# First attention of the second layer in products of 512 columns over shared keys, with both last outputs ahead of all turns

### What is the reference?

```python
def global_latent_attn(x, wq, w_kv_down, w_k_up, w_v_up, wo):
    q = split_heads(x @ wq, H)
    latent = x @ w_kv_down
    k = split_heads(latent @ w_k_up, KVH)
    v = split_heads(latent @ w_v_up, KVH)
    q, k = (rope(q, BASE_G), rope(k, BASE_G))
    q, k = (qk_norm(q), qk_norm(k))
    k, v = (repeat_kv(k), repeat_kv(v))
    i = jnp.arange(x.shape[1])
    causal = i[:, None] >= i[None, :]
    return merge_heads(sdpa(q, k, v, causal)) @ wo
x = hidden
x = x + global_latent_attn(rmsnorm(x, norm1_w), ...)
x = x + local_gqa_attn(rmsnorm(x, norm2_w), ...)
```

### What was edited?

A new function `attend_shared` takes the place of `attend` for this one call. Since the heads j share their keys over all groups, one product takes several groups' queries. There are three sets of scores of 4 products with 512 columns each: keys 0 to 127 with the 256 queries of groups 0 and 1; keys 128 to 255 with the last 128 queries of all four groups; keys 0 to 127 with the queries of groups 2 and 3. The exponentials have 2048, 2048 and twice 1024 elements a partition. Output products run for groups 0 and 1 together, then for groups 2 and 3 by query tile, both ahead of all turns. The first set waits for the queries of two groups in place of one; the third exponential goes to a tensor that held weights of the layer before.

```diff
--- before.py
+++ after.py
@@ -1516,6 +1516,148 @@
     return y
 
 
+def attend_shared(net, ready, scale, wo, dst, add):
+
+    w, PS = net.w, net.PS
+    mask = net.mask_bf["mask_kq"]
+    OUT, LAST_OUT, TURN, V_TURN, WO = 4, (5, 6), (7, 1), (0, 4), (2, 3)
+    early, late, low = net.big[:, 0:4, :], net.room[:, 0:HG * 512].rearrange("p (j c) -> p j c", j=HG), net.big[:, 4:8, :]
+    outT = net.tmps
+    y = PS[:, WO[0]:WO[0] + NT, 0:P]
+
+    def rows(j):
+        return slice(VW * j, VW * (j + 1))
+
+    def by_group(ap):
+        return ap.rearrange("p (g c) -> p g c", g=2)
+
+    with net.stage("shared", "scores_ready exp_ready out_ready out_read turned rec_ready scaled v_turned v_taken projected written stated") as (
+            block, scores_ready, exp_ready, out_ready, out_read, turned, rec_ready, scaled, v_turned, v_taken, projected, written, stated):
+        @block.tensor
+        def _(pe):
+            def when(name):
+                for sem, count in ready[name]:
+                    pe.wait_ge(sem, count)
+
+            def scores(base, k0, queries):
+                for j in range(HG):
+                    ins = pe.matmul(PS[:, base + j, :], net.kT[rows(j), 0, k0:k0 + P], queries(rows(j)), start=False, stop=True, skip_group_check=True)
+                ins.then_inc(scores_ready, 1)
+
+            def weigh(to, kt, j, rhs, start, stop):
+                at = (kt * HEADS + j) * (HD + 1)
+                return pe.matmul(to, net.vflat[:, at:at + VW], rhs, start=start, stop=stop, skip_group_check=True)
+
+            def first_outputs():
+                pe.wait_ge(exp_ready, 2)
+                for j in range(HG):
+                    weigh(PS[rows(j), OUT, :], 0, j, early[:, j, :], True, False)
+                for j in range(HG):
+                    ins = weigh(by_group(PS[rows(j), OUT, :])[:, :, P:TOK], 1, j, low[:, j, 0:TOK], False, True)
+                ins.then_inc(out_ready, 1)
+
+            def last_outputs(t):
+                if t:
+                    for j in range(HG):
+                        weigh(PS[rows(j), LAST_OUT[t], 0:TOK], 1, j, low[:, j, TOK:2 * TOK], True, False)
+                pe.wait_ge(exp_ready, 3 + t)
+                for j in range(HG):
+                    ins = weigh(PS[rows(j), LAST_OUT[t], 0:TOK], 0, j, by_group(late[:, j, :])[:, :, t * P:(t + 1) * P], t == 0, True)
+                ins.then_inc(out_ready, 1)
+
+            def turn_out(gs, t):
+                pe.wait_ge(out_read, 1 if gs[0] == 0 else 2 + t)
+                for g in gs:
+                    ins = pe.transpose(PS[:, TURN[t], g * P:(g + 1) * P], outT[:, g, t * P:(t + 1) * P], w["ident"][:])
+                return ins
+
+            def turn_heads(t):
+                pe.wait_ge(scaled, t + 1)
+                pe.transpose(PS[:, V_TURN[t], 0:P], net.V[:, t, :], w["ident"][:]).then_inc(v_turned, 1)
+
+            def project(t):
+                pe.wait_ge(v_taken, t + 1)
+                pe.matmul(PS[:, WO[t], 0:P], net.RT[:, t * P:(t + 1) * P], wo, start=True, stop=True).then_inc(projected, 1)
+
+            when("pair")
+            scores(0, 0, lambda r: net.qT[r, 0:2, :])
+            when("all")
+            for j in range(HG):
+                pe.matmul(PS[:, HG + j, :].rearrange("p (g c) -> p g c", g=HG), net.ident_bf[:], bc(mask.unsqueeze(1), [P, HG, P]),
+                          start=True, stop=False, skip_group_check=True)
+            scores(HG, P, lambda r: net.qT[r, :, P:TOK])
+            pe.wait_ge(exp_ready, 1)
+            add_masks(net, pe, range(HG), mask, TOK)
+            scores(0, 0, lambda r: net.qT[r, 2:4, :])
+            first_outputs()
+            for t in range(NT):
+                last_outputs(t)
+            turn_out((0, 1), 0)
+            turn_out((2, 3), 0).then_inc(turned, 1)
+            turn_out((0, 1), 1)
+            turn_out((2, 3), 1).then_inc(turned, 1)
+            turn_heads(0)
+            net.keep_warm(pe, WARM_OUT, bank=6)
+            project(0)
+            turn_heads(1)
+            project(1)
+            net.ends["pe"] = (projected, NT)
+            net.keep_warm(pe, WARM_OUT)
+
+        @block.scalar
+        def _(act):
+            for n, (to, base) in enumerate(((early, 0), (low, HG))):
+                act.wait_ge(scores_ready, n + 1)
+                act.activation(to, PS[:, base:base + HG, :], ACT.Exp, scale=scale).then_inc(exp_ready, 1)
+            act.wait_ge(scores_ready, 3)
+            for t in range(NT):
+                to, src = (a.rearrange("p j (g c) -> p j g c", g=2)[:, :, :, t * P:(t + 1) * P] for a in (late, PS[:, 0:HG, :]))
+                act.activation(to, src, ACT.Exp, scale=scale).then_inc(exp_ready, 1)
+            load_table(net, act, ACT.Sqrt)
+            for t in range(NT):
+                act.wait_ge(v_turned, t + 1)
+                act.activation(net.RT[:, t * P:(t + 1) * P], PS[:, V_TURN[t], 0:P], ACT.Identity).then_inc(v_taken, 1)
+            net.ends["act"] = (v_taken, NT)
+
+        @block.vector
+        def _(dve):
+            def take_last(t):
+                dve.wait_ge(out_ready, 2 + t)
+                dve.tensor_copy(outT[:, 2:4, t * P:(t + 1) * P], by_group(PS[:, LAST_OUT[t], 0:TOK])).then_inc(out_read, 1)
+
+            def scale_heads(t):
+                dve.wait_ge(turned, t + 1)
+                o = PS[:, TURN[t], :].rearrange("p (h d) -> p h d", h=HEADS)
+                dve.reciprocal(net.orec[:, t, :], o[:, :, HD]).then_inc(rec_ready, 1)
+                dve.wait_ge(rec_ready, t + 1)
+                dve.tensor_tensor(net.V[:, t, :].rearrange("p (h d) -> p h d", d=HD), o[:, :, 0:HD],
+                                  bc(net.orec[:, t, :].unsqueeze(2), [P, HEADS, HD]), ALU.mult).then_inc(scaled, 1)
+
+            def take_stats(t):
+                dve.wait_ge(projected, t + 1)
+                dve.tensor_tensor(dst[:, t, :], y[:, t, :], add[:, t, :], ALU.add).then_inc(written, 1)
+                dve.wait_ge(written, t + 1)
+                dve.bn_stats(net.stats[:, t, :], dst[:, t, :]).then_inc(stated, 1)
+
+            if net.pool_done is not None:
+                dve.wait_ge(*net.pool_done)
+            dve.wait_ge(out_ready, 1)
+            dve.tensor_copy(outT[:, 0:2, :], by_group(PS[:, OUT, :])).then_inc(out_read, 1)
+            for t in range(NT):
+                take_last(t)
+                scale_heads(t)
+            for t in range(NT):
+                take_stats(t)
+            net.ends["dve"] = (stated, NT)
+            net.written_tiles = [(written, t + 1) for t in range(NT)]
+        if net.pool_done is not None:
+            net.ends["pool"], net.pool_done = net.pool_done, None
+    net.stats_taken = True
+    return y
+
 def attend_band(net, ready, with_max, scale, wo, dst=None, add=None):
 
 
@@ -1735,7 +1877,7 @@
     w = net.w
     masks = lambda pe: add_masks(net, pe, range(HG), net.mask_bf["mask_kq"], 2 * P)
     ready = project_after(net, before, net.X, "ln", w["g_wqkv"], w["cosG"], w["sinG"], masks, once=net.U)
-    attend(net, ready, False, False, HD ** -0.5, HG, w["g_wo"][:], net.U, add=net.U)
+    attend_shared(net, ready, HD ** -0.5, w["g_wo"][:], net.U, net.U)
 
 
 def l1_local(net):

```

### Where does the old version spend its time?

One profiled execution on the slowest core, in us unless ns is written; L12 is line 12 of the kernel. 1 busy time (PEld: TensorE's weight loads), 2 busy tenths in 40 slices (PEclk: granted clock), 3 DMA queues, 4 the chain that ended last, 5 costly groups with the idle time before them and its releaser, 6 DMA issues.

```text
span 321.8 us, 7823 instructions; the slowest of 8 cores (316.5 to 321.8 us)
## 1 busy us (share of the span) xinstructions
PE 280.8 (87%) x3198; PEld 191.0 (59%) x3198; DVE 179.6 (56%) x527; ACT 151.3 (47%) x276; POOL 29.4 (9%) x57
## 2 busy tenths in 40 slices
PE   2789999989798978999989899888998899798983
PEld 1447774655465547997655466544557687585452
DVE  4365887255567454213564545835755786943564
ACT  6336664557242546554325463352466672321360
POOL 5001551000000006000000010000021000100110
PEclk9999999999999999999999999999995999967999
DMA  7999999500000000000000000000000000000000
GB/s 168 311 328 341 336 327 347 176 2 2 2 0 2 2 1 1 3 0 2 0 2 2 0 0 3 2 2 3 0 2 2 3 4 0 4 2 2 2 0 17
DMA packets 2307, 19.33 MB, mean 60 GB/s; under 512 B 224, under 2 KB 864, under 8 KB 1376
## 3 DMA queue, kind: packets, MB, share of 16 engines
q1 hardware_dynamic: 2272, 18.84, 18.2%
HBM read 18.71 MB, written 0.13 MB: 59 GB/s over the span
## 4 chain that ended last, share of the span: by engine, by line
PE 66%; DVE 21%; ACT 5%; issue 4%; DMA 2%; DVEq 1%; SPq 0%; ACTq 0%
PE PS L324 8%; PE PS L1799 6%; PE PS L1820 5%; PE PS L1328 3%; PE PS L1247 3%; PE PS L1211 2%; PE PS L1338 2%; PE PS L936 2%; PE PS L937 2%; PE PS L2192 2%; PE PS L1304 2%; DMA masks<-in_masks 2%; DVE turned L1442 2%; PE PS L2394 1%; PE PS L943 1%
## 5 line engine op out<-in xcount | busy, mean ns | idle before, releaser
L324 PE MATMUL PS<-masks 128*128 128x512 bf16 x186 | 49.5, 385 | 8.1 <-DVE ss L2527 1.1
L182 ACT ACT_TABLE_LOAD x32 | 41.1, 1283 | 1.3 <-PEq L2934 0.7
L324 PEld LDWEIGHTS PS<-masks 128*128 128x128 bf16 x186 | 15.9, 99 | 32.2 <-DVE mv L392 6.1
L1428 ACT ACTIVATE big<-PS 128x1536 f32<-128x1536 f32 (+2 forms) x15 | 17.6, 1194 | 21.3 <-PE PS L1328 21.3
L1247 PE MATMUL PS<-masks 128*128 128x256 bf16 (+1 forms) x104 | 19.6, 287 | 2.4 <-DVE qk L1446 1.5
L1846 ACT ACTIVATE big<-PS,w_l_attend 128x256 f32<-128x256 f32 x32 | 13.6, 478 | 10.5 <-PE PS L1820 10.5
L1442 DVE TENSOR_REDUCE turned<-PS 128x4 f32<-128x512 f32 (+1 forms) x16 | 14.6, 954 | 6.9 <-PE PS L1304 6.9
L1820 PE MATMUL PS<-UT,w_l_up 128*128 128x256 f32 x64 | 15.4, 384 | 0.9 <-ACT big L1846 0.9
L1247 PEld LDWEIGHTS PS<-masks 128*128 128x128 bf16 x104 | 9.2, 97 | 10.8 <-issue 3.8
L1799 PEld LDWEIGHTS PS<-w_l_down,big 128*128 128x128 f32 x128 | 15.3, 192 | 0.3
L1799 PE MATMUL PS<-w_l_down,big 128*128 128x128 f32 x128 | 15.4, 275 | 0.0
(11 more groups left out here) (415 smaller groups left out, 569.5 us busy)
## 6 DMA issues: line engine op xcount, KB each, us to landing
w_l_up<-in_l_up SPq DMA_DIRECT2D x2, 2048.0 KB, 33.4
w_l_down<-in_l_down SPq DMA_DIRECT2D x2, 2048.0 KB, 39.0
w_l_experts<-in_l_experts SPq DMA_DIRECT2D x1, 3038.0 KB, 14.8
w_l<-in_l SPq DMA_DIRECT2D x1, 2993.5 KB, 55.8
w_l_attend<-in_l_attend SPq DMA_DIRECT2D x1, 1724.0 KB, 21.6
w_l_mixer<-in_l_mixer SPq DMA_DIRECT2D x1, 913.0 KB, 46.7
w_l_mixer<-in_l_mixer SPq DMA_DIRECT2D x1, 689.0 KB, 16.7
masks<-in_masks SPq DMA_DIRECT2D x1, 272.0 KB, 5.2
```

Source lines behind the costliest of these rows:

```text
L182: act.preload_act_table(func)
L324: pe.matmul(self.PS[:, bank, :], self.ident_bf[:], self.masks[:, 0:512].bitcast(BF16), start=True, stop=True)
L1428: act.activation(ex[g % 2][:, :, c0:c1], PS[:, base:base + 4, c0:c1], ACT.Exp, scale=scale).then_inc(exp_ready, 1)
```

### What were the times without the change?

| what | us |
| --- | --- |
| median of 3 runs (lowest to highest) | 324.32 (323.90 to 325.13) |
| the profiled execution | 323.57 |
| its span, slowest core | 321.8 |
| PE busy | 280.8 (87%) |
| DVE busy | 179.6 (56%) |
| ACT busy | 151.3 (47%) |
| share of the chain that ended last: PE, DVE, ACT | 66%, 21%, 5% |

### Faster or slower?

Run time went up by 1.0%.

The changed kernel takes 326.9 us (median of all 7 executions, 326.23 to 327.45) against 324.32 us of the kernel before on the same chip (322.66 to 325.13, and one 342.41): ratio 1.0103, 95% interval 1.0072 to 1.0134 (the two medians alone give 1.008). It is slower by about 1%, where 0.3% faster was forecast.

A forecast was written before the change was run, and what follows sets the result against it. The prediction took PE to bound the first attention, whose chain would end at 68.7 to 69.3 us instead of 69.88, saving 0.6 to 1.2 us. So 324.3 less 1.0 gives 323.3 us, 80% range 322.2 to 324.8.

The forecast's parts named there:

- The attention gets 0.6 to 1.2 us shorter: First attention: its chain, 13.1 us long, would end with U at 68.7 to 69.3 us instead of 69.88.
- a set of score products over 512 columns: First attention: scores of 512 columns in 8 records estimated at 1.0 us; the old rate would give 1.15.
- the exponential of 2048 elements: First attention: worked out at 1.88 us from 0.60 us for 512 elements and 1.45 us for 1536.
- follow back to back: First attention: second exponential starts right after the first, ending at 61.6 us, with the last scores fitting under it.
- the 1536 output columns: First attention: PE's output products take 2.6 to 3.2 us, ending at 64.3 to 64.8, with half exponentials hidden under them.
- the tail behind them: After output products: turns 0.55, reciprocal and scaling 0.6, copy 0.44, turns 0.4, then heads' turn through addition 2.3 us.
- Nothing after it changes, so this comes off the end: Behind the first attention: all stays as before, so the 0.6 to 1.2 us saved there shortens the whole kernel.
- The strongest way to slower: PE idles before later products, clock falls in the stage behind, giving back 3 us: 326.2 us; slower by over 0.5%: 0.12.
- The size: Whole kernel: 1.0 us off 324.3, so 323.3 us; chance of staying within 0.5% 0.68.
- the moment alone: Experiments' rival: all behind the attention runs 0.9 us earlier, meeting clock changes elsewhere; no chance given.

### Why was the prediction wrong?

The main cause of the measured outcome: the new attention has 152 instructions fewer in TensorE's stream, and this moved the ends of the 16 KB pieces in which its code is fetched. One now falls 76 products later in a run of 224 small float32 products in the fourth layer, 170 us behind the attention, where the fetch isn't hidden. TensorE stands there for 0.6 to 1.9 us on every core (0.2 or less before) and does more of the work around it at half rate, so that the stretch around the run takes 12.28 us in the mean of the cores, 10.01 before: 2.3 us lost, 1.2 by the stop and 1.0 by slower work. With 104 filler instructions more ahead of the old kernel, which gives its code the same placement, the stretch took 12.29 us, and the mean core of four executions 319.7 to 323.7 us against 317.4 to 318.5 of the old kernel beside it (the slowest core 328.0 to 329.3 us in three of them, 322.1 in the fourth). With 152 more ahead of the changed kernel the stretch took 9.53 us and the kernel 322.8 and 323.4 us.

- *The attention gets 0.6 to 1.2 us shorter.* Right: 12.27 us instead of 13.18 on the slowest cores, 0.9 us. Most terms held: a set of score products over 512 columns took 1.1 us where 1.0 was estimated and 1.15 named as the slower rate; the exponential of 2048 elements took 1.88 us as worked out; the 1536 output columns took 2.79 us in a range of 2.6 to 3.2; the tail behind them took 4.3 us, which is what its terms add up to (they give an end at 68.6 to 69.1 us, where 68.7 to 69.3 was written). One piece of the path was left out: the four mask products of 512 columns took 0.97 us between the first two sets of scores, so the second exponential waited 0.16 us for its scores and did not follow back to back.
- *Nothing after it changes, so this comes off the end.* This is the step that failed. The instructions behind are the same, but their place in the stream isn't, and in one dense run that place decides whether a fetch shows: 2.3 us in the mean of the cores, more than the 0.9 us saved. That the stream moves could have been read ahead: the scores alone go from four times 16 records to three times 8, and the page of the kernel before lists 25 code packets of 16 KB. What the move would cost could not.
- *The strongest way to slower: TensorE idles in the attention, the clock falls in the stage behind, 326.2 us.* The time is near the measured 326.9, but not for that reason. The granted clock is 1.00 in the attention and in the 20 us behind it, on all eight cores. With 0.8 us of copies added at the end of the new attention, three of eight cores did fall to half rate for 3.4 us just behind it; and in the six other profiled executions, with either attention, one to three cores had such a spell some 30 us behind the first score product. In the loss that was measured the clock has a part only 170 and 210 us later.
- *The size.* On the mean core: 1.0 us saved, 2.3 us lost in the scan stretch, and 1.0 us lost in the stretch behind 280 us (11.4 us at full rate, 14.9 with 10.2 us at half rate, 16.35 with 13.7 us). This makes 2.3 us; the mean core went from 318.4 to 320.5. On the slowest cores, counted from the first score product, the terms are -0.9, +1.5, +1.45 and +1.7 us, and the slower one started 0.85 us sooner; the span went from 321.8 to 324.5. The last term is a spell at half rate at 180 us, which 2 of 8 cores had after and none before; as kernels of either placement have it on up to 2 cores, it is put down to chance.

That the moment alone did it is refuted: with 0.80 us of copies on the vector engine added at the end of the new attention, the run of 224 products began at 239.9 to 244.7 us (240.2 to 242.2 in the old kernel), and the stretch still took 12.21 us, the kernel 1.0128 (1.0048 to 1.0207) of the one before. That the stop is a wait for code is read from two things: 104 instructions put in move the break to the same product as 152 taken out, which a piece of 256 explains; and on all 32 cores with the late break TensorE goes on 1.2 to 1.5 us after the end of a 16 KB packet on its code queue.

What stays open is why the clock stays low longer with the late break, in the stretch around the run and again behind 280 us. In the profiled executions the half rate behind 280 us lasted 13.7 us on 11 of 32 cores with the break behind 210 products; with the early break it was never over 10.2 us, and that on 3 of 24 cores. So it goes with the placement in these executions; by which steps was not tried. Nor do these runs settle by how much the new attention with its code well placed beats the old one on the slowest core.

### What carries over to other kernels?

A change that adds or takes instructions on an engine moves the code of everything behind it, and a dense run of tiny instructions far away can begin or cease to wait for its own fetch. If an edit does what it should where it was made and the end doesn't follow, compare the same stretches of both traces, look for idle time put down to "issue" in the middle of a run, and see whether the break moved by the number of instructions that the edit took. Then fill or cut ahead of the run, in filler work that waits anyway, before judging the edit.

### What did the runs show of the hardware?

- A run of float32 products of 32 x 64 goes at 210 in 2.72 us, 420 instructions with their weight loads; at that rate one fetch of code on the way cost up to 1.9 us, while the 15 or 16 fetches between 20 and 237 us of each core of the seven profiled executions showed no wait of TensorE on "issue" of over 0.21 us.
- A semaphore increment on TensorE's queue is not a cheap filler: with 74 of them PE stood 12.3 us ahead of its first product and with 80 13.2 us, where it had stood 5.2; that is about 0.165 us for each increment. Cutting filler products of 512 columns into four of 128 cost no more than executions differ anyway: the first score product came at 56.10 us in the mean of the cores with 25 cut and at 56.64 with 17, and at 55.91 to 56.37 in three executions without.
